# Layer-norm inverse roots computed on GpSimd instead of ScalarE, with a new instruction order, in a fused vision tower

## The chip, the core and the metric

The kernel runs on one core of a Trainium2 chip. The metric is the device time of one execution in microseconds; shorter is better.

## What is computed

A token-mixing block, an attention block and a mixture of experts, on 64 batches of 256 tokens with 256 channels. Cut to what matters:

```python
# token mixing (per batch n)
q, k, v = proj(Wq_w, Wq_b), proj(Wk_w, Wk_b), proj(Wv_w, Wv_b)
ew, ek = exp(w_bias * local_mask), exp(k)
y = sigmoid(q) * einsum('ts,nsd->ntd', ew, ek * v) / einsum('ts,nsd->ntd', ew, ek)
h = y @ out_w + out_b + flatten(x)
h = (h - mean(h)) * rsqrt(var(h) + 1e-05) * ln_g + ln_b              # norm 0
# attention on _layernorm(h), 16 heads of 16                         # norm 1
S = einsum('bhnd,bhmd->bhnm', Q, K) / 4
W_tau   = softmax(S)
W_sigma = 1 / ((1 + abs(S) / beta) ** 2 + t ** 2);  W_sigma /= W_sigma.sum(-1)
f = 0.5 * W_tau @ V + 0.5 * W_sigma @ V
y = f @ Wo.T + bo
h = h + x1 + ln_w * (y - mean(y)) * rsqrt(var(y) + 1e-05) + ln_b      # norm 2; x1 is _layernorm(h)
# experts on _layernorm(h): top 2 of 8, gelu between two products    # norm 3
h = h + experts(_layernorm(h))
```

## The kernel before

The program has two stages. The tower goes through 64 batches and writes, for each, the residual rows `h2`, the normalised rows `x2` and the slots of the tokens in the experts' tables; then `experts` gathers the rows, multiplies, and adds the results. The change touches the tower only.

The tower is a software pipeline written out by hand: each engine has a function `step(i, nb)` that lists what it does in step i, for batches i+3 (A), i+2 (B), i+1 (X), i (M), i-1 (C) and i-2 (D). `turns` runs the steps, the middle ones as a loop of eight steps a trip. An engine works through its list in order; `need` makes it wait for the semaphore of what a step reads or overwrites. Nothing else orders the engines.

What a batch goes through, by the names of the code: `kv`, `q_tok` (projections on TensorE into the bank `a_ps`), `ek_tile`, `ekv_tile`, `exp_minus_q`, `den`, `denominators`, `reciprocal`, `num`, `mixed_values`, `mix_out`; then `stats` 0, `rsqrt` 0, `normalise` 0, `mixer_norm` (GpSimd), `stats` 1, `rsqrt` 1, `normalise` 1, `x1_transposed`; `project` (q and k), `qk_bias`, and the split of q and k in three bf16 parts (`part_high`, `remainder`, `part_mid`, `part_low`). SyncE stores the parts (`store_qk`) and reads them back as stacked operands, nine DMAs into `q_stack` and `k_stack` (`load_stacks`, line 479; two buffers each, so a load waits until `shifted_scores 7` of the batch two before has read its buffer).

The attention: `max_scores` 0 to 15 (one per head, one bank `b_ps`) with `head_max` on VectorE between them, `max_parts`, `keep_busy` (eight products that nobody reads), `max_transposed`, ScalarE's `maxrow_copy` into `mrow` and its DMA into three rows of `q_stack` (`load_maxrow`, line 859). `shifted_scores 0` waits for that DMA; the eight `shifted_scores` (99 rows) feed `softmax_weights`, the eight `raw_scores` (96 rows) feed `magnitudes`, `polynomial` (GpSimd) and `cauchy_weights` (ScalarE), both lines at 636. Then `weighted`, `weighted_copy`, `weighted_transposed`, `norm_quad`, `f_transposed`, `y_proj`, `y_bias`, `stats`/`rsqrt`/`normalise` 2, `attention_norm` (GpSimd, writes `h2`), `stats`/`rsqrt`/`normalise` 3 (writes `x2`), `x2_transposed`, `logits`, `keep_logits`, and once in eight steps the choice and placing of the tokens.

`rsqrt` of each of the four norms is on ScalarE, lines 819 and 822: a logarithm of two variances per partition and an exponential with scale -0.5.

Of the kernel before, what the change touches and what calls it, by code (L numbers as in the profile page):

```python
# [12 lines left out]
ALU = mybir.AluOpType  # L13
# [188 lines left out]
def tower(nc, g):  # L202
# [10 lines left out]
    with ctx:  # L213
# [29 lines left out]
        eps = sb("eps", [P, 1])  # L243
        identb = sb("identb", [P, P], BF16)
# [95 lines left out]
        with nc.Block() as block:  # L340
# [55 lines left out]
            def _(dve):  # L396
                fills = [(zero_f, 0.0), (ones_b[:, :], 1.0), (eps[:, :], EPS), (one[:, :], 1.0), (filled[:, :, :], 0.0)]
# [54 lines left out]
        with nc.Block() as block:  # L452
            @block.sync
            def _(sp):
# [53 lines left out]
            def _(pe):  # L508
# [214 lines left out]
                def step(i, nb):  # L723
# [8 lines left out]
                    on(B, 2, den, 0)  # L732
                    on(M, 0, max_scores, 10)
                    on(B, 2, den, 1)
                    on(M, 0, raw_scores, 1)
                    on(M, 0, max_scores, 11)
                    on(C, -1, weighted_transposed, 1)
                    on(M, 0, max_scores, 12)
                    on(C, -1, shifted_scores, 6)
                    on(B, 2, num, 0)  # L740
                    on(B, 2, num, 1)
                    on(C, -1, weighted, 2, 0)
                    on(C, -1, weighted, 2, 1)
                    on(M, 0, max_scores, 13)
                    on(M, 0, raw_scores, 2)
                    on(C, -1, shifted_scores, 7)
                    on(C, -1, weighted_transposed, 2)
                    on(M, 0, max_scores, 14)
                    on(B, 2, mix_out, 0)
                    on(M, 0, max_scores, 15)  # L750
                    on(B, 2, mix_out, 1)
                    on(M, 0, keep_busy)
                    on(C, -1, weighted, 3, 0)
                    on(M, 0, raw_scores, 3)
                    on(M, 0, max_transposed)
                    on(C, -1, weighted, 3, 1)
                    on(X, 1, project_v)
                    on(A, 3, kv, 0)
                    on(D, -2, x2_transposed)
                    on(M, 0, raw_scores, 4)  # L760
                    on(M, 0, shifted_scores, 0)
                    on(D, -2, logits)
                    on(X, 1, max_scores, 0)
                    on(B, 2, x1_transposed)
                    on(M, 0, shifted_scores, 1)
                    on(X, 1, max_scores, 1)
                    if counted:
                        positions(counted, i + -2 if D else None)
                    on(C, -1, weighted_transposed, 3)
                    on(A, 3, kv, 1)  # L770
                    on(X, 1, max_scores, 2)
                    on(M, 0, shifted_scores, 2)
                    on(B, 2, project, 0, counted)
                    on(X, 1, max_scores, 3)
                    on(M, 0, raw_scores, 5)
                    on(M, 0, weighted, 0, 0)
                    on(X, 1, max_scores, 4)
                    on(M, 0, weighted, 0, 1)
                    on(M, 0, raw_scores, 6)
                    on(M, 0, shifted_scores, 3)  # L780
                    on(X, 1, max_scores, 5)
                    on(B, 2, project, 1)
                    on(A, 3, q_tok)
                    on(M, 0, weighted_transposed, 0)
                    on(X, 1, max_scores, 6)
# [15 lines left out]
            def _(act):  # L801
# [96 lines left out]
                def step(i, nb):  # L898
# [13 lines left out]
                    if D:  # L912
                        copy_out(i + -2, t_ps, f_t, "ft_full", "ft_ready", (("y_full", 0),))
# [817 lines left out]
```

## Time and profile before

| | |
|---|---|
| median of 3 runs | 4664.27 us |
| lowest, highest | 4656.8, 4665.7 us |
| profiled execution | 4653.29 us, of it 4651.5 us span |
| mean granted TensorE clock | 0.971 |
| tower | about 0 to 3080 us |
| experts | about 3080 us to the end |

In the profile, engines are PE (TensorE products), PEld (its weight loads), DVE (VectorE), ACT (ScalarE), POOL (GpSimd) and SP (SyncE, which issues DMAs); a q behind the name marks the issue of a DMA. "L610" is line 610 of the kernel. The share of busy time is read beside the waits: an engine may be busy less than another and still set the pace by what it waits for. Ends of products are modelled, so the distance from start to start says more than the duration.

### The profile page before, as it was taken

What the parts mean: (1) busy time and instruction counts of PE and PEld (TensorE: products, weight loads), DVE (VectorE), ACT (ScalarE), POOL (GpSimd) and SP (SyncE); (2) the same over time, 40 slices, a digit from 0 to 9 for tenths busy, and PEclk for the clock granted to TensorE, in tenths of its full rate; (3) what the DMA queues carried; (4) which work ended last, traced back from release to release, by engine and by line L of the source; (5) the groups of instructions that cost most, each with busy time, mean ns of one, the idle gap of its engine ahead of it and who ended that gap; (6) DMA issues with size and microseconds to landing.
All of it is one profiled execution on the core that took longest, in us unless ns stands there. A gap on an engine that the chain in (4) does not pass through costs nothing. (4 is left out here: it accounts for less than half of the span.)

```text
span 4651.5 us, 100497 instructions
## 1 busy us (share of the span) xinstructions
PE 4331.4 (93%) x33344; PEld 3425.5 (74%) x33408; DVE 3245.5 (70%) x6444; ACT 2925.1 (63%) x4250; POOL 2756.0 (59%) x2504
## 2 busy tenths in 40 slices
PE   5999999999999999999999999739999999999998
PEld 3677776666766766676766767429999999999997
DVE  3788888878887887887887788635555555555554
ACT  1899898888888988988888889722222222222221
POOL 3565566666666666666666666644555555555553
PEclk9999999999999999999999999869999999999999
DMA  3333333323332423242423233222323323322222
GB/s 102 66 80 67 76 67 73 79 61 75 66 79 61 83 58 80 62 81 57 84 65 75 61 79 71 42 75 46 64 45 63 62 44 63 54 54 45 45 46 32
DMA packets 182832, 300.94 MB, mean 65 GB/s; under 512 B 35301, under 2 KB 155367, under 8 KB 169063
## 3 DMA queue, kind: packets, MB, share of 16 engines
q1 hardware_dynamic: 121622, 224.34, 22.3%
q0 software_dynamic: 57344, 67.41, 9.0%
q10 hardware_dynamic: 3408, 3.67, 0.4%
q8 instruction: 216, 3.54, 0.4%
q14 instruction: 242, 1.97, 0.2%
HBM read 170.80 MB, written 123.21 MB: 63 GB/s over the span
## 5 line engine op out<-in xcount | busy, mean ns | idle before, releaser
L1628 ACT ACTIVATE h_f<-h_ps 128x512 f32<-128x512 f32 x512 | 305.5, 599 | 997.7 <-PE h_ps L1596 979.7
L1015 DVE TENSOR_REDUCE rmax<-b_ps 128x2 f32<-128x512 f32 x1024 | 702.8, 686 | 222.0 <-PE b_ps L610 216.6
L1531 POOL DMA_INDIRECT out<-eo,out_id x256 | 429.9, 1679 | 513.3 <-DMA out<-eo,out_id 318.8
L1039 DVE TENSOR_SCALAR z_sb<-raw_ps 128x1024 int32<-128x1024 int32 x512 | 624.0, 1219 | 58.9 <-PE raw_ps L636 38.9
L878 ACT ACTIVATE u_sb<-u_sb,one 128x1024 f32<-128x1024 f32 x512 | 588.8, 1150 | 97.0 <-POOL u_sb L1297 81.9
L1297 POOL TENSOR_TENSOR u_sb<-zb 128x512 f32<-128x512 f32 x512 | 533.1, 1041 | 120.2 <-POOL zb L1293 97.3
L1608 PE MATMUL o_ps<-w_hi,ht_hi 128*128 128x256 f32 x2048 | 581.2, 284 | 0.0
L1608 PE MATMUL o_ps<-w_lo,ht_hi 128*128 128x256 f32 x2048 | 576.2, 281 | 0.0
L1608 PE MATMUL o_ps<-w_hi,ht_lo 128*128 128x256 f32 x2048 | 576.2, 281 | 0.0
L866 ACT ACTIVATE p_sb<-sh_ps 128x1024 f32<-128x1024 f32 x512 | 520.2, 1016 | 68.0 <-PE sh_ps L636 68.0
L884 ACT ACTIVATE g_sb<-u_sb 128x1024 f32<-128x1024 f32 x512 | 541.8, 1058 | 29.9 <-PE pv_ps L650 2.9
L1293 POOL TENSOR_SCALAR zb<-z_sb,slope,offset 128x512 f32<-128x512 f32 x512 | 396.3, 774 | 168.0 <-DVE z_sb L1039 128.6
L610 PE MATMUL b_ps<-k_stack,q_stack 96*128 96x256 bf16 x2048 | 405.1, 280 | 76.8 <-DVE rmax L1015 66.6
L874 ACT ACTIVATE u_sb<-z_sb,offset,slope 128x512 f32<-128x512 f32 x512 | 416.9, 814 | 63.4 <-DVE z_sb L1039 63.4
L1673 DVE TENSOR_TENSOR eo<-o_ps,slots 128x512 f32<-128x512 f32 x128 | 88.5, 692 | 466.3 <-PE o_ps L1608 466.3
L1596 PE MATMUL h_ps<-xt_hi,w_hi 128*128 128x512 f32 x1024 | 404.7, 395 | 2.1 <-DVE xt_lo L1654 2.1
L1596 PE MATMUL h_ps<-xt_hi,w_lo 128*128 128x512 f32 x1024 | 405.6, 396 | 0.0
L1596 PE MATMUL h_ps<-xt_lo,w_hi 128*128 128x512 f32 x1024 | 404.4, 395 | 0.0
L636 PE MATMUL sh_ps<-q_stack,k_stack 99*128 99x256 bf16 x2048 | 319.7, 279 | 84.8 <-DMA q_stack<-mrow 72.2
L1608 PEld LDWEIGHTS o_ps<-w_hi,ht_lo 128*128 128x128 f32 x2048 | 385.6, 188 | 0.0
L1608 PEld LDWEIGHTS o_ps<-w_hi,ht_hi 128*128 128x128 f32 x2048 | 385.6, 188 | 0.0
L1608 PEld LDWEIGHTS o_ps<-w_lo,ht_hi 128*128 128x128 f32 x2048 | 385.4, 188 | 0.0
(172 smaller groups left out, 9667.8 us busy)
## 6 DMA issues: line engine op xcount, KB each, us to landing
qk_dram<-qkp SPq DMA_DIRECT2D x384, 128.0 KB
q_stack<-qk_dram SPq DMA_DIRECT2D x384, 128.0 KB
k_stack<-qk_dram SPq DMA_DIRECT2D x64, 384.0 KB
xb<-in_x SPq DMA_DIRECT2D x64, 256.0 KB, 4.0
k_stack<-qk_dram SPq DMA_DIRECT2D x64, 256.0 KB
x_dram<-x SPq DMA_DIRECT2D x64, 256.0 KB, 4.6
out<-h SPq DMA_DIRECT2D x64, 256.0 KB, 5.5
w_raw<-in_w_experts SPq DMA_DIRECT2D x7, 2048.0 KB, 8.0
```

Source lines behind the costliest of these rows:

```text
L610: mm = pe.matmul(b_ps[:, lt * 256:lt * 256 + 256], q_stack[b][0:SROWS, slot(h), lt * P:lt * P + P], k_stack[b][0:SROWS, slot(h), :], start ...
L866: act.activation(dst.rearrange("p j m n -> p (j m n)"), sh_ps[:, :, :, :].rearrange("p j m n -> p (j m n)"), ACT.Exp, scale=SC).then_inc(s ...
L874: act.activation(u_sb[b][:, 0, :], z_sb[b][:, 0, :], ACT.Square, scale=slope[:, h:h + 1], bias=offset[:, h:h + 1])\
L878: act.activation(u_sb[b][:, :, :].rearrange("p j n -> p (j n)"), u_sb[b][:, :, :].rearrange("p j n -> p (j n)"), ACT.Ln, bias=one[:, 0:1]) ...
L884: act.activation(dst.rearrange("p j m n -> p (j m n)"), u_sb[b][:, :, :].rearrange("p j n -> p (j n)"), ACT.Exp, scale=-1.0).then_inc(s["g ...
L1015: dve.tensor_reduce(rmax[:, slot(h), :], b_ps[:, :].rearrange("p (l m) -> p l m", l=2), AX, ALU.max)\
L1039: dve.tensor_scalar(z_sb[b][:, :, :].rearrange("p j n -> p (j n)").bitcast(I32), raw_ps[:, :, :, :].rearrange("p j m n -> p (j m n)").bitc ...
L1293: pool.tensor_scalar(zb[:, :], z_sb[b][:, 1, :], slope[:, h:h + 1], offset[:, h:h + 1], ALU.mult, ALU.add)\
L1297: pool.tensor_tensor(u_sb[b][:, 1, :], zb[:, :], zb[:, :], ALU.mult).then_inc(s["u_pool"], 1)
L1531: pool.indirect_dma_start(out=out, out_offset=bass.IndirectOffsetOnAxis(ap=out_id[q.b][:, j:j + 1], axis=0), in_=eo[q.b][:, j, :], in_offs ...
L1596: mm = pe.matmul(h_ps[f % 4][:, :], w[:, piece, col:col + P], v[q.b][:, dk, :], start=(dk == 0 and n == 0), stop=(dk == 1 and n == 2))
L1608: mm = pe.matmul(o_ps[:, j, :], v[q.b][:, f, j * P:j * P + P], w[:, piece, col:col + 256], start=(f == 0 and n == 0), stop=(f == fts - 1 a ...
```

## The change

`rsqrt` moves from ScalarE to GpSimd. There it is an addition of 1e-5 and a power of -0.5, both on two elements per partition; `half` is a new constant of -0.5. The lists of all five engines are written anew. The core of the diff, with the lists in which the prediction follows steps:

```diff
+        half = sb("half", [P, 2])
...
                 def step(i, nb):
+                    if has(i + -1, nb):
+                        store_h2(i + -1)
                     if has(i + 4, nb) and i.c + 4 >= 2:
                         load_x(i + 4)
                     if has(i + 2, nb):
                         load_stacks(i + 2)
+                    if has(i + 3, nb):
+                        store_qk(i + 3)
                     if has(i + -1, nb):
                         store_x2(i + -1)
-                    if has(i + -1, nb):
-                        store_h2(i + -1)
-                    if has(i + 3, nb):
-                        store_qk(i + 3)
...
-                def rsqrt(n, k, used, per):
-
-                    need(act, s[f"ag{k}"], n.before(2, 2))
-                    act.activation(lnv[k][:, :], mv[k][:, :, 1], ACT.Ln, bias=eps[:, 0:1]).then_inc(s[f"lv{k}"], 1)
-                    need(act, s[f"lv{k}"], n.before(1, 1))
-                    need(act, s[used], n.before(per))
-                    act.activation(rs[k][:, :], lnv[k][:, :], ACT.Exp, scale=-0.5).then_inc(s[f"rs{k}"], 1)
...
+                def rsqrt(n, k, used, per):
+                    need_alone(pool, passed["pool"], s[f"ag{k}"], n.before(2, 2))
+                    pool.tensor_scalar(lnv[k][:, :], mv[k][:, :, 1], EPS, None, ALU.add).then_inc(s[f"lv{k}"], 1)
+                    need_alone(pool, passed["pool"], s[f"lv{k}"], n.before(1, 1))
+                    need_alone(pool, passed["pool"], s[used], n.before(per))
+                    pool.tensor_tensor(rs[k][:, :], lnv[k][:, :], half[:, :], ALU.pow).then_inc(s[f"rs{k}"], 1)
```

TensorE's order around the row maxima. Before, a step has, from `shifted_scores 7` to `shifted_scores 0`:

```python
on(C, -1, shifted_scores, 7)
on(C, -1, weighted_transposed, 2)
on(M, 0, max_scores, 14)
on(B, 2, mix_out, 0)
on(M, 0, max_scores, 15)
on(B, 2, mix_out, 1)
on(M, 0, keep_busy)
on(C, -1, weighted, 3, 0)
on(M, 0, raw_scores, 3)
on(M, 0, max_transposed)
on(C, -1, weighted, 3, 1)
on(X, 1, project_v)
on(A, 3, kv, 0)
on(D, -2, x2_transposed)
on(M, 0, raw_scores, 4)
on(M, 0, shifted_scores, 0)
```

After:

```python
on(C, -1, shifted_scores, 7)
on(B, 2, mix_out, 1)
on(C, -1, weighted_transposed, 2)
on(M, 0, keep_busy)
on(D, -2, x2_transposed)
on(M, 0, max_transposed)
on(M, 0, raw_scores, 1)
on(D, -2, logits)
on(A, 3, kv, 0)
on(C, -1, weighted, 3, 0)
on(C, -1, weighted, 3, 1)
on(M, 0, raw_scores, 2)
on(M, 0, shifted_scores, 0)
```

ScalarE's list has, after: `weighted_copy 2` and `cauchy_weights 7` of C, the copy `x2_t` of D, `maxrow_copy`, `softmax_weights 7` of C, `cauchy_weights 0`, and so on; before, `maxrow_copy` followed `cauchy_weights 1` and the `rsqrt` of norms 0 and 3. GpSimd's list after: `residual` (B), `polynomial` 3 and 4 (M), `remainder`, `part_low` (B), `polynomial` 5, `rsqrt` 2 (C), `polynomial` 6, `attention_norm` (C), `polynomial` 7, `rsqrt` 3 (C), `rsqrt` 0 (A), `polynomial` 0 (X), `mixer_norm` (A), `polynomial` 1, `rsqrt` 1 (A), `polynomial` 2, `scatter`. On VectorE `y_bias` and norm 2 are now those of batch C, and `max_parts` follows `head_max 15` directly.

## Rows read from the trace of the kernel before

**Rows 1.** The page, part 1: busy us (share of the span) xinstructions

```profile
PE 4331.4 (93%) x33344; PEld 3425.5 (74%) x33408; DVE 3245.5 (70%) x6444; ACT 2925.1 (63%) x4250; POOL 2756.0 (59%) x2504
```

**Rows 2.** Windows: us, busy PE, PEld, DVE, ACT, POOL, clock, DMA share, GB/s

```profile
1340.50:1391.60 51.10, 45.69 (x401) 33.20 (x399) 40.61 (x91) 40.27 (x57) 30.32 (x28) 0.97 0.29 63
...
1437.30:1487.80 50.50, 47.15 (x369) 35.07 (x370) 36.60 (x75) 40.49 (x58) 30.39 (x29) 0.90 0.33 69
...
1532.00:1576.00 44.00, 42.45 (x369) 31.12 (x369) 36.31 (x74) 39.88 (x58) 30.34 (x28) 1.00 0.38 74
```

**Rows 3.** Waits of PE, 1000 to 2000 us: total us, times, longest

```profile
PE sh_ps L636 <- DMA q_stack<-mrow: 24.6, 20, 2.9
```

**Rows 4.** Timeline of PE in an ordinary step: start, us busy, instruction, [idle before]

```profile
1523.33 0.60 PE L636 MATMUL sh_ps<-q_stack,k_stack 99*128 99x256 bf16 x4
...
1524.20 0.38 PE L610 MATMUL b_ps<-k_stack,q_stack 96*128 96x256 bf16 x2
...
1526.52 1.00 PE L555 MATMUL a_ps<-xid,xb 65*128 65x64 f32 x8
...
1530.10 1.07 PE L650 MATMUL pv_ps<-p_sb,v_sb 128*32 128x256 f32 x16
...
1532.86 1.99 PE L598 MATMUL b_ps<-wva,x_t 128*128 128x256 f32 x8
1534.69 1.06 PE L518 MATMUL a_ps<-wkv_sb,xb 65*128 65x128 f32 x8
...
1536.03 0.60 PE L636 MATMUL raw_ps<-q_stack,k_stack 96*128 96x256 bf16 x4
1537.66 0.60 PE L636 MATMUL sh_ps<-q_stack,k_stack 99*128 99x256 bf16 x4 [1.03 <-DMA q_stack<-mrow]
1538.09 0.96 PE L691 MATMUL t_ps<-wg_sb,x_t 128*128 128x8 f32 x8
1538.90 0.38 PE L610 MATMUL b_ps<-k_stack,q_stack 96*128 96x256 bf16 x2
```

**Rows 5.** Timeline of ACT in the same step

```profile
1532.05 0.38 ACT L853 ACTIVATE mrow<-b_ps 48x256 bf16<-48x256 bf16 x1 [0.95 <-PE b_ps L623]
1532.46 0.75 ACTq L859 DMA_DIRECT2D q_stack<-mrow  x1
...
1536.73 0.59 ACT L828 ACTIVATE x_t<-t_ps 128x512 f32<-128x512 f32 x1
```

**Rows 6.** Timeline of SP in the same step: DMA issues

```profile
1524.10 2.77 SPq L479 DMA_DIRECT2D q_stack<-qk_dram  x6
1526.91 1.35 SPq L479 DMA_DIRECT2D k_stack<-qk_dram  x3
```

**Rows 7.** Timeline of SP in the 50.5 us step

```profile
1430.82 3.06 SPq L479 DMA_DIRECT2D q_stack<-qk_dram  x6
```

**Rows 8.** Timeline of ACT in the 50.5 us step

```profile
1437.76 0.75 ACTq L859 DMA_DIRECT2D q_stack<-mrow  x1
```

**Rows 9.** Timeline of PE in the 50.5 us step

```profile
1444.80 0.60 PE L636 MATMUL sh_ps<-q_stack,k_stack 99*128 99x256 bf16 x4 [2.87 <-DMA q_stack<-mrow]
...
1452.69 3.51 PE L590 MATMUL t_ps<-x_t,wqa 128*128 128x256 f32 x8
```

**Rows 10.** Timeline of ACT, last batch

```profile
3011.48 0.74 ACTq L859 DMA_DIRECT2D q_stack<-mrow  x1
```

**Rows 11.** Timeline of PE, last batch

```profile
3014.34 0.60 PE L636 MATMUL sh_ps<-q_stack,k_stack 99*128 99x256 bf16 x4 [0.34 <-DMA q_stack<-mrow]
```

**Rows 12.** Groups by line, 1000 to 2000 us: busy us, mean ns | idle before

```profile
L1297 POOL TENSOR_TENSOR u_sb<-zb 128x512 f32<-128x512 f32 x174 | 181.2, 1041 | 49.7 <-POOL zb L1293 44.3 <-ACT g_sb L884 5.4
...
L819 ACT ACTIVATE lnv<-mv,eps 128x2 f32<-128x2 f32 x88 | 25.0, 284 | 0.0
...
L822 ACT ACTIVATE rs<-lnv 128x2 f32<-128x2 f32 x88 | 18.0, 204 | 3.0
```

**Rows 13.** Groups by line of POOL, whole span, shapes kept apart

```profile
L1526 POOL COPY out_id<-slots 128x4 uint32<-128x4 uint32 x4 | 0.7, 187 | 7.0 <-DMA out<-eo,out_id 7.0
```

More of the change, by code:

```diff
@@ L750, in step @@
                     on(M, 0, max_scores, 15)
+                    on(M, 0, raw_scores, 0)
+                    on(C, -1, shifted_scores, 7)
                     on(B, 2, mix_out, 1)
+                    on(C, -1, weighted_transposed, 2)
                     on(M, 0, keep_busy)
+                    on(D, -2, x2_transposed)
+                    on(M, 0, max_transposed)
+                    on(M, 0, raw_scores, 1)
+                    on(D, -2, logits)
+                    on(A, 3, kv, 0)
                     on(C, -1, weighted, 3, 0)
-                    on(M, 0, raw_scores, 3)
@@ L755, in step @@
-                    on(M, 0, max_transposed)
                     on(C, -1, weighted, 3, 1)
[L757 to L760, printed above, removed]
+                    on(M, 0, raw_scores, 2)
                     on(M, 0, shifted_scores, 0)
[L762 to L765, printed above, removed]
@@ L766, in step @@
-                    on(X, 1, max_scores, 1)
                     if counted:
                         positions(counted, i + -2 if D else None)
+                    on(X, 1, project_v)
+                    on(M, 0, shifted_scores, 1)
+                    on(B, 2, x1_transposed)
                     on(C, -1, weighted_transposed, 3)
+                    on(M, 0, raw_scores, 3)
+                    on(M, 0, shifted_scores, 2)
+                    on(X, 1, max_scores, 0)
+                    on(B, 2, project, 0, counted)
@@ L770, in step @@
+                    on(X, 1, max_scores, 1)
                     on(A, 3, kv, 1)
                     on(X, 1, max_scores, 2)
-                    on(M, 0, shifted_scores, 2)
-                    on(B, 2, project, 0, counted)
+                    on(M, 0, raw_scores, 4)
+                    on(B, 2, project, 1)
                     on(X, 1, max_scores, 3)
+                    on(M, 0, weighted, 0, 0)
+                    on(M, 0, weighted, 0, 1)
+                    on(M, 0, shifted_scores, 3)
@@ L775, in step @@
+                    on(X, 1, max_scores, 4)
                     on(M, 0, raw_scores, 5)
-                    on(M, 0, weighted, 0, 0)
-                    on(X, 1, max_scores, 4)
-                    on(M, 0, weighted, 0, 1)
-                    on(M, 0, raw_scores, 6)
[L780 to L785, printed above, removed]
@@ L786, in step @@
-                    on(M, 0, raw_scores, 7)
-                    on(M, 0, shifted_scores, 4)
-                    on(C, -1, f_transposed, None if B else counted)
-                    on(X, 1, max_scores, 7)
+                    on(M, 0, weighted_transposed, 0)
+                    on(X, 1, max_scores, 5)
+                    on(C, -1, f_transposed, None if B else counted)
+                    on(A, 3, q_tok)
+                    on(X, 1, max_scores, 6)
+                    on(M, 0, shifted_scores, 4)
@@ L898, in step @@
                 def step(i, nb):
-                    A, B, X, M, C, D = (has(i + d, nb) for d in (3, 2, 1, 0, -1, -2))
+                    A, B, M, C, D = (has(i + d, nb) for d in (3, 2, 0, -1, -2))
                     choice = chosen_in(i, nb)
@@ L918, in step @@
+                    on(M, 0, softmax_weights, 0)
+                    on(C, -1, weighted_copy, 3)
                     if choice:
                         gate_odds(choice)
[L920 to L926 removed]
```

187 lines of the change are left out of this document (91 added, 96 removed).

## The prediction, made before the change was run

> **What bounds the kernel now.** I read the page first: TensorE (PE) is busy 93% of the span, ScalarE (ACT) 63% and GpSimd (POOL) 59% [rows 1]. The page's 40 slices show two stages, and the change touches only the first: the tower, 64 batches in a software pipeline, up to about 3080 us. Then I cut the tower into steps of one batch (from one copy `mrow` to the next) and asked for busy time, granted clock and length of each: an ordinary step takes 44.0 us at full clock, with PE busy for 42.5, ACT 39.9, DVE 36.3 and POOL 30.3 [rows 2]. So PE is the bound, and the eight small ScalarE operations that the change removes are not on it. Most steps are like it. Where a trip of the loop begins, a step takes 51.1 us, and at one place of the trip, in most trips, about 50 at a mean clock of 0.90 [rows 2].
>
> The waits of PE name what is left to win: most of its idle time is one wait a step, `shifted_scores 0` for the DMA that brings the row maxima into `q_stack` [rows 3]. The timeline of PE through an ordinary step shows it: the last work before it starts at 1536.03, takes 0.44 (the scores and the transposes, two such together, take 0.87 from 1523.33 to 1524.20), and the scores start at 1537.66: a hole of 1.19 us [rows 4]. The rest of the step is work, so no order of the instructions can bring a step under some 42.2 to 42.8 us, a gain of 3 to 4% of the tower at most.
>
> **When the row maxima land.** This decides the case, so I followed it through three queues. SyncE issues the nine loads of the next batch's stacks at 1524.10, 0.77 us after `shifted_scores 7` started (it frees the buffer) [rows 4, 6]. ScalarE issues the maxima at 1532.46, 8.36 us later [rows 5], and they land (the scores start) at 1537.66: 5.20 us after their issue, 13.56 after the first stack load. In the 50.5 us step the stack loads began at 1430.82 [rows 7], the maxima left at 1437.76, only 6.94 us later [rows 8], and landed at 1444.80 [rows 9]: 7.04 us after their issue, but 13.98 after the stack loads. Four further batches, the first one among them, whose maxima left 6.2 to 7.1 us behind the stacks landed 13.1 to 13.6 after them; the 50 or so that left at 8.3 landed at 12.8 to 14.3. The last batch has no stacks in flight, and its maxima, issued at 3011.48 [rows 10], landed at 3014.34 [rows 11]: 2.86 us. So while the stacks are on their way the landing hangs on their start and not on the issue of the maxima. All nine had been issued before the maxima left in each case (the last at 1526.91, done 1.35 later [rows 6]).
>
> **The change, part by part.**
>
> Rsqrt leaves ScalarE: 4 logarithms of 0.284 and 4 exponentials of 0.204 us, 1.95 us a step [rows 12]. They are hidden behind PE, which has 2.6 us more to do than ACT. Worth 0 on the path; what cover is lost elsewhere this pays.
>
> Rsqrt enters GpSimd: 4 additions and 4 powers on 2 elements. No row shows a power. The nearest is the copy of 4 elements, 0.187 us with its own line [rows 13]; the far end is the product of 512 elements per partition, 1.04 us [rows 12]. I take 0.19, since two elements are nearer to four, so 8 x 0.19 = 1.5 us a step, at most 8.3. With 30.3 us busy out of 44, POOL holds 1.5 us without trouble; at 8.3 its polynomials would come near the path. Behind each waiting rsqrt stand a polynomial (ScalarE's logarithm needs it) and the mixer's rows, and VectorE's normalisations wait for its result. A gain below zero is excluded: an added instruction on an in-order engine gives nothing back.
>
> PE's new order. The work between `shifted_scores 7` (starts the stack loads) and `shifted_scores 0` (needs the maxima) is what hides the landing. Before it is 1536.47 - 1523.33 = 13.14 us. The new order takes `max_scores 14`, `mix_out 0` and `max_scores 15` out of this stretch (1524.20 to 1526.52, 2.32 us), and `project_v`, now behind `shifted_scores 0` (1532.86 to 1534.69, 1.83 us). It puts in `logits` (1538.09 to 1538.90, 0.81 us), and the two raw scores in it are still two [all rows 4]. That leaves 13.14 - 2.32 - 1.83 + 0.81 = 9.80 us.
>
> Where the maxima leave. Behind `shifted_scores 7` come `mix_out 1`, a transpose, `keep_busy` and now `x2_transposed`: 0.87 + (1530.10 - 1526.52) = 4.45 us until that transpose starts [rows 4]. Its end 0.6 later frees ScalarE's copy `x2_t` (0.59 [rows 5]), which now stands ahead of `mrow`, and 0.41 after `mrow` starts the DMA leaves [rows 5]: about 6.0 us behind `shifted_scores 7`, so 5.3 behind the stack loads (0.77). These still wait for the same scores: SyncE now waits for `h2` and issues that store and `load_x` first, but I place `h2` (GpSimd's attention norm, behind polynomial 6) some 2 us before them. The nine loads are issued within 4.2 us, so they are still all ahead of the maxima.
>
> The new wait. Landing at 0.77 + 13.56 = 14.33 us after `shifted_scores 7`, against 9.80 us of work: a hole of 4.5 us in place of 1.2. Bounds: the longest latency from issue, 7.04, gives 6.0 + 7.04 - 9.8 = 3.2; 13.98 gives 5.0. Nothing is issued on PE past this wait, and `project_v`, the value bias, all `max_scores` of the next batch and `project` stand behind it.
>
> The clock. In the 50.5 us step the profile puts 2.87 us of idle before the scores, against 1.03 in an ordinary one; the step is 6.5 us longer, so 6.5 - 1.84 = 4.7 us are not the wait but half clock: the project that follows, 8 matmuls, takes 3.51 us at 1452.69, and the mean clock is 0.90 [rows 2, 4, 9]. A hole of 4.5 us is longer, and every step will have it. Part of the low period then falls in the hole itself, so I take 4.2 us a step, bounds 3 and 5.1 (a tenth of 50.5).
>
> All other moves (qk_bias and its splits a third of a step earlier, `y_bias` and its norm one batch earlier in the order, `residual`, `raw_scores 0`) are on ACT, DVE and POOL, or change places on PE at the same length. I cost them at nothing: in a step of 51 us these engines have 11 us or more of slack, which covers them. Were the hole small, this cover would be gone, and the chain scatter, residual, polynomials, remainder, `part_mid`, head maximum would cost up to 0.7 us a step (my walk of the orders).
>
> The sum: 44.0 - 1.2 + 4.5 + 4.2 = 51.5 us, 7.5 more than now. Of 64 steps the first and the last two have no stacks pair like this: 61 x 7.5 = 458. Five steps have part of it already (4 to 6.5 us each): -26. Net +432 on the profiled execution of 4653.3 us: 5085; the median run is 11 us above that execution, so 5095.
>
> **A rule that speaks against it.** The Trainium skill ("DMA: Bandwidth & Descriptors", section "Queues, rings and completion order") says that each DMA engine takes turns between the queues that have work, packet by packet. By that rule the few packets of the maxima would not wait for the stacks' end, and the latency from issue would not grow when they leave earlier; the rows above disagree (7.04 against 5.20 us), but none has an issue as early as the change's.
>
> **The rivals.**
> 1. Constant latency: the maxima land 5.2 us after their issue, whatever is ahead. Hole 6.0 + 5.2 - 9.8 = 1.4 us, no clock loss: a step of 44.2, up to 44.9 with the POOL chain. Time 4655 to 4700. For it: the uniform 5.2 of ordinary steps; against: five of five early issues. The rule above is this one.
> 2. Faster: the new order moves the `x2` and `h2` stores away from the maxima, and they land in 2.9 us as in the last batch: 6.0 + 2.9 = 8.9 < 9.8, no hole. It decides from a latency under 3.8 us on. A step of 42.8, and the four low-clock steps gone: 61 x -1.2 - 22 = -95, so 4570. Against: the stack loads themselves, issued just ahead [rows 6], stay ahead of the maxima, and the last batch, which shows 2.86, had none.
> 3. The hole is there but the clock is not lost: 3.3 x 61 = +201: 4865. Against: all five larger holes lost it.
> 4. The power is slow: over some 3.5 us each, POOL has more than 51 us to do and becomes the bound; above 5180.
>
> **How the numbers follow.** Forecast 0.60, rival 1 0.17, rival 2 0.12, rival 3 0.08, rival 4 0.03. The forecast's own range is 4945 (hole 3.2, clock 3) to 5180 (hole 5.0, clock 5.1). The range has to leave out rival 2, rival 4 and a little of rival 1: 4660 to 5180. A measurement here tells 0.2% from no change. Faster: rival 2 and 0.02 of rival 1, 0.14; within 0.2%: 0.06 of rival 1; slower the rest, 0.80.
>
> **What would show it.** PE's wait for the maxima grows from 24.6 us in 1000 [rows 3] to about 80; the DMA leaves 5.3 us after the stack loads and lands 13 to 14 after them; the granted clock of every step falls to about 0.9; ACT and DVE lose busy share. Landing 5 us after issue shows rival 1, under 3.8 rival 2. I am wrong if SyncE's stack loads come behind the maxima, since no row tells what then happens, or if waits for POOL, not for this DMA, lead PE's list.

## The result, and the profile after

The changed kernel takes 4945.3 us (median of 4 runs, 4938.9 to 4947.5) against 4665.0 of the kernel before on the same chip: a ratio of 1.060, 95% interval 1.058 to 1.062, or 280 us slower. The profiled execution took 4945.4 us.

The page of the changed kernel: span, busy times, and the group of the shifted scores (busy us, mean ns | idle before, and what ended most of it).

```profile
span 4943.7 us, 100996 instructions
...
PE 4412.9 (89%) x33344; PEld 3466.8 (70%) x33408; DVE 3262.9 (66%) x6445; ACT 2848.1 (58%) x3738; POOL 2996.5 (61%) x3016
...
L637 PE MATMUL sh_ps<-q_stack,k_stack 99*128 99x256 bf16 x2048 | 333.2, 288 | 211.8 <-DMA q_stack<-mrow 198.5
```

PE is at 89% where it was at 93% [rows 1]; ACT lost 77 us of work and POOL gained 240, far more than the 512 new small instructions at the forecast's 0.19 us would give (97). The shifted scores waited 198.5 us for the maxima; in the kernel before this wait was 72.2 us over the whole run.

Windows of the changed kernel, same columns as [rows 2]: an ordinary step, and the step that comes once in each trip of eight batches.

```profile
2022.40:2070.80 48.40, 43.81 (x366) 32.05 (x365) 36.83 (x74) 38.76 (x50) 33.89 (x36) 0.96 0.33 68
1450.80:1515.30 64.50, 49.02 (x400) 35.85 (x398) 40.33 (x92) 39.17 (x51) 34.21 (x37) 0.89 0.27 56
```

The ordinary step grew from 44.0 to 48.4 us at a clock of 0.96, and this other one from 51.1 to 64.5. I summed the steps of the tower, from the first issue of the maxima to the last: 2888.6 us before, 3178.3 after, so all but 2 us of the difference of the spans (292 us) lie there. Of these 290 us, 93 come from six steps only (305.8 to 398.6), 197 from the 57 others (3.5 each).

*The ordinary step.* SyncE, ScalarE and TensorE of the changed kernel (start, us busy, instruction, [idle before]):

```profile
2017.71 2.65 SPq L480 DMA_DIRECT2D q_stack<-qk_dram  x6
2020.41 1.35 SPq L480 DMA_DIRECT2D k_stack<-qk_dram  x3
```

```profile
2021.92 0.60 ACT L821 ACTIVATE x_t<-t_ps 128x512 f32<-128x512 f32 x1 [1.31 <-PE t_ps L567]
2022.42 0.36 ACT L846 ACTIVATE mrow<-b_ps 48x256 bf16<-48x256 bf16 x1
2022.81 0.76 ACTq L852 DMA_DIRECT2D q_stack<-mrow  x1
```

```profile
2026.57 0.61 PE L637 MATMUL raw_ps<-q_stack,k_stack 96*128 96x256 bf16 x4
2031.23 0.83 PE L637 MATMUL sh_ps<-q_stack,k_stack 99*128 99x256 bf16 x4 [4.05 <-DMA q_stack<-mrow]
2031.85 3.38 PE L599 MATMUL b_ps<-wva,x_t 128*128 128x256 f32 x8
2035.07 0.60 PE L637 MATMUL sh_ps<-q_stack,k_stack 99*128 99x256 bf16 x4
```

The stacks start at 2017.71, the maxima leave at 2022.81, 5.1 us later, and they land at 2031.23: 13.5 us after the stacks and 8.4 after their own issue. TensorE has nothing from 2027.01 to 2031.23, 4.2 us against 1.2. `project_v` then takes 3.22 us until the next start, against 1.83 in [rows 4]: half clock. With the scores' own 0.62 for 0.44 that is 1.6 us. The step adds up: 44.0 - 1.2 + 4.2 + 1.6 = 48.6.

The same step, cut in two: from `shifted_scores 7` to `shifted_scores 0`, and on to the next `shifted_scores 7`. First the kernel before, then the changed one (columns as in [rows 2]):

```profile
1523.33:1537.66 14.33, 13.25 (x108) 9.59 (x106) 12.09 (x31) 12.05 (x20) 9.95 (x11) 1.00 0.86 150
1537.66:1567.33 29.67, 29.20 (x260) 21.54 (x261) 24.18 (x43) 27.69 (x39) 20.40 (x19) 1.00 0.13 38
```

```profile
2016.93:2031.23 14.30, 10.12 (x92) 7.19 (x90) 9.94 (x27) 8.69 (x12) 9.55 (x13) 1.00 0.83 143
2031.23:2065.33 34.10, 33.82 (x276) 25.02 (x277) 26.89 (x48) 30.07 (x38) 24.24 (x24) 0.95 0.12 36
```

The first part ends with the landing and is as long as before. The whole loss stands in the second, 34.10 us against 29.67: it now holds the work that was taken out of the first, and it begins at half clock. Windows from the stacks' start on, and behind the scores:

```profile
2017.71:2028.70 10.99, 9.34 (x83) 6.42 (x83) 8.35 (x22) 7.91 (x10) 7.41 (x10) 1.00 1.00 164
2031.46:2034.85 3.39, 3.39 (x12) 2.70 (x10) 0.79 (x1) 1.51 (x2) 1.84 (x3) 0.50 0.02 5
```

For 11 us from the start of the stacks the core's 16 DMA engines are busy all the time (share 1.00). Behind the scores the granted clock is at half for 3.4 us, which costs 1.7.

*The step once a trip.* Waits of VectorE, then of TensorE, in 1450.8 to 1515.3 of the changed kernel (us in total, times, longest):

```profile
DVE payload L1105 <- DMA slot_dram<-payload,slot_u: 8.5, 1, 8.5
```

```profile
PE b_ps L611 <- DVE rmax L1004: 7.9, 2, 7.6
```

The timelines of VectorE and of GpSimd there:

```profile
1465.59 0.69 DVE L997 TENSOR_TENSOR v_sb<-b_ps,row_bv 128x512 f32<-128x512 f32 x1 [1.17 <-PE b_ps L599]
1474.78 0.19 DVE L1105 CAST payload<-tok_ids 128x32 uint32 x1 [8.50 <-DMA slot_dram<-payload,slot_u]
```

```profile
1467.29 1.09 POOL L1311 DMA_INDIRECT slot_dram<-payload,slot_u  x1 [0.17 <-issue]
...
1471.22 0.98 POOL L1311 DMA_INDIRECT slot_dram<-payload,slot_u  x1 [0.30 <-issue]
```

`gate` overwrites `payload`, so it waits until GpSimd's scatters have read it. The change moved `gate` in VectorE's list from behind `head_max` 2 to ahead of `head_max` 0. There it waits before any of the step's four scatters has been issued (1467.29 to 1471.22), and all `head_max` of the next batch stand behind it, with TensorE behind them.

*The roots.* Groups by line of GpSimd in the changed kernel, whole span, and VectorE's wait for them:

```profile
L1243 POOL TENSOR_TENSOR rs<-lnv,half 128x2 f32<-128x2 f32 x256 | 182.4, 712 | 59.8 <-POOL lnv L1240 54.5
...
L1240 POOL TENSOR_SCALAR lnv<-mv 128x2 f32<-128x2 f32 x256 | 57.6, 225 | 224.5 <-DVE mv L970 224.5
```

```profile
DVE x L977 <- POOL rs L1243: 111.7, 101, 2.1
```

A power takes 0.71 us on two elements per partition, the addition 0.23. VectorE's normalisation waits for it 101 times, 1.1 us on the mean. What these waits cost the kernel is another question (e4, e8, e9).

### The profile page after: what moved, and what is told of

Its sections match the earlier page's. It is cut to its first block and busy times, and to the rows that moved or that the text cites. A ratio compares the mean times of both kernels' runs of the same rounds, so it can differ in the third digit from the quotient of the medians.

```text
span 4943.7 us, 100996 instructions
## 1 busy us (share of the span) xinstructions
PE 4412.9 (89%) x33344; PEld 3466.8 (70%) x33408; DVE 3262.9 (66%) x6445; ACT 2848.1 (58%) x3738; POOL 2996.5 (61%) x3016
## 5 line engine op out<-in xcount | busy, mean ns | idle before, releaser
L637 PE MATMUL sh_ps<-q_stack,k_stack 99*128 99x256 bf16 x2048 | 333.2, 288 | 211.8 <-DMA q_stack<-mrow 198.5
L637 PEld LDWEIGHTS sh_ps<-q_stack,k_stack 99*128 99x128 bf16 x2048 | 190.3, 101 | 332.7 <-issue 275.3
```

The lines of the kernel that those rows point to most:

```text
L637: mm = pe.matmul(ps[:, j, mt, :], k_stack[b][0:nrows, slot(2 * pair + j), mt * P:mt * P + P], q_stack[b][0:nrows, slot(2 * pair + j), :], ...
```

## The experiments

The first four each undo one part of the changed kernel, or fill a hole in it.

**e1: the gate at its late place.**

```diff
-                    if counted:
-                        gate(counted, counted_last(i, nb), spent)
                     on(X, 1, head_max, 0)
...
-                    if counted:
-                        place(counted)
...
                     on(X, 1, head_max, 7)
+                    if counted:
+                        gate(counted, counted_last(i, nb), spent)
                     on(C, -1, y_bias)
                     on(B, 2, part_mid)
                     on(X, 1, head_max, 8)
+                    if counted:
+                        place(counted)
```

> The kernel after, with the gates' computation (its copy into payload waits until the scatter DMAs of the old payload have landed) moved on VectorE from before head_max 0 to behind head_max 7, and place behind head_max 8. Theory: six steps (one a trip) lose 8.5 us on VectorE to that wait, 7.6 of them on TensorE, and some clock behind it; moved behind the scatter they go. The six long steps of 61 to 69 us fall to about 54, and the time by 55 to 75 us, to 4870 to 4890. The hole before shifted_scores 0 (4.1 us) stays. Rival: the long steps are long because a trip of the loop begins there (7 us over in the kernel before too), and the wait only overlaps it: the time stays within 10 us of 4945.

Measured 4893.6 us (4888.8 to 4901.0), 1.050 [1.045, 1.055]: 52 us less than the changed kernel, a little under the 55 to 75 expected. The six steps fell from 398.6 to 348.6 us in sum, the other 57 stayed (2776.7 against 2779.8). So this wait is worth 50 us, and it is a cause on its own. The wait for the maxima was almost untouched, 191.0 us against 198.5.

**e2: the roots back on ScalarE, all else as changed.** The old `rsqrt` stands in ScalarE's list behind `cauchy_weights 7` (norms 3 and 0), behind `ek_tile 0` (norm 1) and behind `softmax_weights 5` (norm 2).

```diff
-                    pool.tensor_scalar(lnv[k][:, :], mv[k][:, :, 1], EPS, None, ALU.add).then_inc(s[f"lv{k}"], 1)
-                    pool.tensor_tensor(rs[k][:, :], lnv[k][:, :], half[:, :], ALU.pow).then_inc(s[f"rs{k}"], 1)
+                    act.activation(lnv[k][:, :], mv[k][:, :, 1], ACT.Ln, bias=eps[:, 0:1]).then_inc(s[f"lv{k}"], 1)
+                    act.activation(rs[k][:, :], lnv[k][:, :], ACT.Exp, scale=-0.5).then_inc(s[f"rs{k}"], 1)
```

> The kernel after in all its orders, but rsqrt back on ScalarE (logarithm and exponential), at places of ScalarE's list next to where the results are needed. Theory: where rsqrt runs costs nothing, since both engines have 10 us of slack in a step that TensorE and one DMA set: within 0.3% of 4945, and the hole before shifted_scores 0 stays at 4.1 us. Rival: four times 0.93 us of addition and power on GpSimd, and VectorE's 1.7 us wait for one of them, are on the path: 0.7 to 3.7 us a step less, 4710 to 4900.

Measured 4885.0 us (4881.4 to 4888.1), 1.047 [1.043, 1.053]: 60 us less than the changed kernel, more than the theory allowed and inside the range of the rival. In this run ScalarE is later: the maxima leave 6.5 us after the stacks instead of 5.1, and TensorE's wait for them is almost gone. Its waits over the whole run are others:

```profile
PE raw_ps L637 <- DVE z_sb L1040: 88.7, 65, 6.5
PE t_ps L567 <- DVE x L989: 49.6, 56, 10.0
```

and an ordinary step still takes 47.45 us at a clock of 0.93. So the hole before `shifted_scores 0` is not the only one that these orders hold: when it closes, the idle time moves ahead to `raw_scores`, which waits for VectorE to read the bank. The 60 us don't show by themselves that the roots cost this much on GpSimd: the half clock has moved with the idle time, from behind the scores to the stretch ahead of them, which the landing ends in any case (windows at e9).

**e3: `project_v` back ahead of the scores.**

```diff
                     on(M, 0, raw_scores, 2)
+                    on(X, 1, project_v)
                     on(M, 0, shifted_scores, 0)
-                    on(X, 1, project_v)
                     on(M, 0, shifted_scores, 1)
```

> The kernel after, with project_v (1.83 us) put back ahead of shifted_scores 0. Theory: the landing of the maxima hangs on the stack loads, 13.3 us behind them, so the hole shrinks by just the work put in, from 4.2 to 2.4 us, and TensorE's clock still falls in some steps: 1.8 to 3.0 us a step, 4765 to 4835. Rival: the maxima land a fixed 8.2 us after their issue because of what stands on ScalarE's side; then the same hole shrinks too, but its landing behind the stack loads is not what stays constant (this one is told apart in hold_stacks). Second rival: what follows (value bias, head maxima) was late anyway and the time stays: 4930 to 4950.

Measured 4908.2 us (4906.5 to 4909.6), 1.053 [1.048, 1.058], a gain of 37 us where 110 to 180 were expected. The waits of TensorE:

```profile
PE sh_ps L637 <- DMA q_stack<-mrow: 106.1, 49, 3.0
PE sh_ps L637 <- ACT p_sb L859: 63.1, 57, 1.1
```

The hole is cut to half, as expected, since the work ahead of it is 1.8 us longer. But with nothing between `shifted_scores 0` and 1, the second finds the only bank taken until ScalarE has read the first, 1.1 us in 57 steps: that is 63 us given back. Both orders around `project_v` pay.

**e4: the hole filled with multiplications without use.**

```diff
+                def fill_hole(n):
+                    need(pe, s["mt_ready"], n.before(1, 1))
+                    for k in range(17):
+                        pe.matmul(b_ps[:, :], identb[:, :], k_stack[n.par][:, 2 * (k % 8):2 * (k % 8) + 2, :], start=True, stop=True)
...
                     on(M, 0, raw_scores, 2)
+                    on(M, 0, fill_hole)
                     on(M, 0, shifted_scores, 0)
```

> The kernel after, with 17 more products that nobody reads (3.6 us, the form of keep_busy) in the hole before shifted_scores 0. They shorten nothing and only keep TensorE busy. Theory: 1.6 to 2 us of every step behind the hole are half clock; with the hole filled the clock stays at 1.00 and a step takes 46.7 in place of 48.4: 85 to 110 us less, 4835 to 4860. Rival: the half clock costs nothing because other engines are late then too: 4945, or longer if the products get in the way.

Measured 4873.8 us (4867.8 to 4893.3), 1.047 [1.041, 1.052]: 72 us less, for work that computes nothing (85 to 110 were expected). An ordinary step in its two parts, then on TensorE:

```profile
2010.12:2024.55 14.43, 13.63 (x107) 8.85 (x107) 10.09 (x27) 8.68 (x12) 9.83 (x13) 1.00 0.83 141
2024.55:2056.88 32.33, 32.04 (x276) 23.91 (x277) 26.89 (x49) 30.05 (x38) 25.00 (x24) 1.00 0.12 38
```

```profile
2020.41 3.62 PE L625 MATMUL b_ps<-k_stack,identb 128*128 128x512 bf16 x16
2024.55 0.60 PE L643 MATMUL sh_ps<-q_stack,k_stack 99*128 99x256 bf16 x4 [0.53 <-DMA q_stack<-mrow]
```

The maxima land no earlier (13.6 us after the stacks), and the clock is 1.00. The step of 46.8 is 44.0 with 4.2 in place of 1.2 (47.0). This measures the clock's part by itself: 48.4 - 46.8 = 1.6 us a step. The second part of the step is 32.33 us at full clock, still 2.7 above the 29.67 of the kernel before: that is the moved work (the forecast's figures give 2.32 + 1.83 - 0.81 = 3.34 for it).

The next three ask what the landing hangs on.

**e5 and e6: the transfer of the maxima in three parts**, on the changed kernel and on the one before (there the other DMAs' places are the old ones).

```diff
-                    act.dma_start(q_stack[n.par][SROWS:SROWS + NPART, :, :], mrow[:, :]).then_inc(maxrow_in[n.par], 16)
+                    for part in range(NPART):
+                        act.dma_start(q_stack[n.par][SROWS + part:SROWS + part + 1, :, :].rearrange("r h n -> r (h n)"),
+                                      mrow[nh * part:nh * part + nh, :]).then_inc(maxrow_in[n.par], 16)
```

> The kernel after, with the DMA of the row maxima (48 rows of mrow into three partitions of q_stack) cut into three, one for each part: 16 rows of mrow into one partition, the shape that the stack loads have. The same bytes; three issues of 0.75 us in place of one. Theory A, the landing waits its turn behind all that was issued before: they still land 13.3 us behind the first stack load, the hole stays at 4.1 us or grows with the two added issues: 4940 to 5000. Theory B, the landing is slow because this DMA has few rows at one side and so runs on few DMA engines, each with many packets that take turns with the stacks' packets: with three DMAs of the other shape the landing comes within 2 to 5 us of the last issue, the hole falls to 0 to 2 us and the clock stays: 4780 to 4860. The Trainium skill, page DMA: Bandwidth & Descriptors, section Why a DMA increments its semaphore by 16 and not by 1, speaks for B: the number of engines is the largest, up to 16, that divides the slowest dimension on both sides, which is 3 and 48 for the one DMA and 16 and 16 for each of the three.

> The kernel before, with the same cut of the maxima's DMA into three. Its hole is 1.2 us a step, and four steps lose 4 to 6.5 us by a later landing. Theory A (behind all that was issued): same as before or up to 1% slower by the issues, 4660 to 4700. Theory B (few engines): the hole goes, 64 x 1.2 and some 20 us of the four steps, less what the two added issues cost ScalarE: 4570 to 4620.

e5 took 4945.3 us (4940.8 to 4952.1), 1.061 [1.058, 1.065]: no change against the changed kernel. Its ScalarE and TensorE:

```profile
2018.23 1.82 ACTq L853 DMA_DIRECT2D q_stack<-mrow  x3
```

```profile
2021.18 1.94 PE L651 MATMUL pv_ps<-p_sb,v_sb 128*32 128x256 f32 x16 [1.13 <-ACT p_sb L861]
...
2026.79 1.03 PE L637 MATMUL sh_ps<-q_stack,k_stack 99*128 99x256 bf16 x4 [1.00 <-DMA q_stack<-mrow]
```

The stacks of this step started at 2013.13, so the maxima landed 13.66 us after them, in parts as they had whole. The spread over more DMA engines did come about, as far as the packets tell: the page counts 6288 on the queue that the maxima use, against 3408. That is 45 more a batch, and it fits one closing packet from each of 16 engines for each of the three DMAs, 48 in place of 3. It didn't help, so theory B is out. The 1.1 us that ScalarE is longer at issuing only moves the idle time forward. e6 took 4750.4 us (4749.4 to 4753.1), 1.019 [1.016, 1.023], with landings at 12.4 to 14.7 after the stacks: dearer than expected. TensorE waited 90.4 us for the maxima, against 72.2 in the kernel before, and the mean clock was 0.956, against 0.971; how the two added issues make this wasn't traced.

**e7: the stacks held until the maxima have landed** (changed kernel).

```diff
                     need_alone(sp, passed["sp"], s["raw_full"], (n + -1).before(8))
+                    if has(n + -1, nb):
+                        need_alone(sp, passed["sp"], maxrow_in[(n + -1).par], (n + -1).landed(16))
```

> The kernel after, with the stack loads held on SyncE until the maxima of the batch ahead have landed. No stack is in flight then when the maxima leave. Theory: they land 2.9 us after their issue as the last batch's did, the hole before shifted_scores 0 goes, but the stack loads start some 8 us later and max_scores 0 of the next batch, 4 to 5 us of work behind shifted_scores 0, waits for them instead: a hole of 7 to 9 us there, a step of 50 to 53 us, 5050 to 5200. Rival (the landing is slow for another reason, say the scatter's or the h2 store's DMAs): the latency stays at 5 to 8 us even without stacks in flight.

Measured 5083.1 us (5076.9 to 5087.6), 1.090 [1.087, 1.094]. Issues on ScalarE and on SyncE, and TensorE's waits:

```profile
2019.84 0.77 ACTq L854 DMA_DIRECT2D q_stack<-mrow  x1
```

```profile
2022.65 2.65 SPq L482 DMA_DIRECT2D q_stack<-qk_dram  x6
```

```profile
PE b_ps L613 <- DMA k_stack<-qk_dram: 312.6, 64, 6.7
```

SyncE goes on 2.8 us after the maxima left, so they had landed by then, as fast as in the last batch of the kernel before (2.86 us, [rows 10, 11]). With the same instruction in the same place, 2.8 us without the stacks in flight and 8.4 with them: the stacks make the latency, not the queue that issues it. The packets in the traces say where the time goes: in the changed kernel the first packet of the maxima runs 10.2 to 11.6 us after the start of the stacks, when these are nearly through, and here 1.4 us after the issue. So it is not only the semaphore that comes late. Why they get no turn among the stacks' packets isn't shown. The price is a new hole of 6.7 us at the next `max_scores 0`, which needs the stacks: the loads that delay the maxima can't simply go behind them.

**e8: the kernel before, with the roots alone on GpSimd**: `rsqrt` 2 behind polynomial 0, 0 and 3 behind polynomial 2, 1 behind polynomial 3, which goes ahead of the scatters.

```diff
                     on(X, 1, polynomial, 0)
+                    on(C, -1, rsqrt, 2, "yn_ready", 2)
                     on(C, -1, attention_norm, (ring + 3) % 4)
                     on(X, 1, polynomial, 1)
                     on(X, 1, polynomial, 2)
+                    on(A, 3, rsqrt, 0, "hn_ready", 2)
+                    on(C, -1, rsqrt, 3, "x2_ready", 2)
                     on(A, 3, mixer_norm)
+                    on(X, 1, polynomial, 3)
+                    on(A, 3, rsqrt, 1, "x1_ready", 2)
                     for n in scattered_in(i, nb):
                         scatter(n, block_of(n, nb))
-                    on(X, 1, polynomial, 3)
```

> The kernel before in its orders, with rsqrt alone moved to GpSimd, at places of its list next to where the results are needed (polynomial 3 moves ahead of the scatter, rsqrt 1 between the two). Theory: TensorE's order and the maxima's DMA set the step; rsqrt on GpSimd costs nothing or little: 4640 to 4720, with the hole before shifted_scores 0 at 1.2 us. Rival: in a step of 44 us GpSimd's 3.7 us more (four additions of 0.22 and powers of 0.71) and the longer way of the results make polynomials and normalisations late: 1 to 3 us a step, 4730 to 4850.

Measured 4761.5 us (4754.7 to 4765.0), 1.022 [1.019, 1.025]: with the roots' move, at these places, the old orders too lose 2%, as the rival had it. (Polynomial 3 moved with them; that wasn't tried alone.) VectorE's wait for the roots, and two steps in windows (an early one, and one in the main part of the tower):

```profile
DVE x L977 <- POOL rs L1243: 83.6, 65, 1.6
```

```profile
298.41:342.17 43.76, 42.47 (x374) 31.18 (x370) 36.71 (x74) 38.39 (x49) 30.10 (x33) 1.00 0.36 74
1904.65:1950.58 45.93, 42.90 (x374) 31.19 (x370) 36.09 (x74) 38.43 (x49) 34.13 (x37) 1.00 0.33 71
```

The early step, in which GpSimd does 30.1 us of work, is as long as before. The later one has the same TensorE work and 34.1 us on GpSimd, among it the scatters' issues, and is 2 us longer. In it most of GpSimd's instructions also stand 0.2 to 0.3 us apart, which in the early step they don't. That the roots cost where they meet a busy stretch of GpSimd fits this; which of the two differences does it wasn't tried.

The last four ask whether the parts add, and where the rest is.

**e9: e1 and e2 at once.** (Both edits as above.)

> The changed kernel with two parts undone at once: the gate of the counted batch and its placing back at their late place in VectorE's list, and the inverse roots back on ScalarE by logarithm and exponential, at the places that e2 had. Alone they gave -52 and -60 us. If they act at different places (the gate once a trip of eight batches, the roots in every step), they add: 4945 - 52 - 60 = 4833 (4820 to 4845). Rival: both removed waits of the same VectorE chain, and what is behind comes late next; then the pair is worth little more than one, 4870 to 4885.

Measured 4838.6 us (4834.3 to 4842.5), 1.035 [1.032, 1.038]: 107 us less than the changed kernel, against 52 + 60 = 112. They add. What stays is 165 us against the kernel before in the runs beside it (4673.9), 174 against its median in the result. An ordinary step in its two parts:

```profile
1559.20:1574.35 15.15, 13.24 (x92) 9.33 (x91) 10.00 (x26) 9.96 (x18) 6.77 (x7) 0.77 0.74 123
1574.35:1606.68 32.33, 32.04 (x279) 23.87 (x276) 26.40 (x48) 30.34 (x40) 23.68 (x22) 1.00 0.14 43
```

```profile
1566.46 1.02 PE L637 MATMUL raw_ps<-q_stack,k_stack 96*128 96x256 bf16 x4 [1.38 <-DVE z_sb L1040]
1568.84 2.05 PE L519 MATMUL a_ps<-wkv_sb,xb 65*128 65x128 f32 x8
```

```profile
1563.41 0.73 DVE L989 TENSOR_SCALAR x<-h,mv,rs 128x256 f32<-128x256 f32 x2 [2.54 <-ACT rs L823]
```

(windows, TensorE's timeline, VectorE's). TensorE is busy for 45.3 us instead of 42.4 to 42.5: behind a wait of 1.4 us for `z` it goes on at half clock (`kv` shows 2.05 us, in [rows 4] 1.06). VectorE came late to `z` because it had waited 2.5 us for norm 3's root, which e2's place in ScalarE's list makes late; in the changed kernel, with the root on GpSimd, the wait at this place of VectorE's list was 0.29 us. `raw_scores 1`, which the new order has right behind the transposes of the maxima, is what passes the delay on to TensorE.

But all this stands in the first part of the step, which the landing ends: it takes 15.15 us in place of 14.3, so wait and half clock together cost 0.8 us there. The second part is 32.33 us at full clock, as long as in e4. e4 has its roots on GpSimd and e9 on ScalarE, so in an ordinary step of these orders it makes no difference there which engine computes them. The 60 us of e2 are therefore for the most part the half clock, moved ahead of the scores: 1.8 us less in the second part, 0.8 more in the first, some 55 us in 57 steps. And of the 3.5 us that this step has over 44.0, 2.7 are the second part, the moved work.

**e10: e9 with the filler of e4.**

> As e9, with e4's 17 multiplications without use between the last piece ahead of shifted_scores 0 and the scores themselves. If e4's 72 us are clock that a hole at this place costs in every step, they come on top: about 4762. Rival, which I hold likelier: with the roots on ScalarE the idle time already stands mostly elsewhere (the raw scores' wait for z, e2), so a filler at this place finds less of a hole to fill: 4790 to 4825.

Measured 5013.1 us (4996.7 to 5030.4), 1.073 [1.069, 1.078]: 175 us more than e9, worse than both expectations. TensorE in the step whose stacks started at 1229.28:

```profile
1243.86 3.61 PE L625 MATMUL b_ps<-k_stack,identb 128*128 128x512 bf16 x16
1247.31 0.60 PE L643 MATMUL sh_ps<-q_stack,k_stack 99*128 99x256 bf16 x4
```

The filler starts 14.6 us after the stacks, when the maxima have landed. There is no hole here any more, so its 3.6 us are added to this step (51.15 against 47.48 in e9), and on the mean of the tower 2.6 to a step. The half clock stands ahead of the filler in this kernel (mean clock 0.82 from `shifted_scores 7` to the scores, 1.00 behind them), so there was none behind the scores to win back: e2 and e4 take away the same loss and don't add.

**e11: e9 with `project_v` ahead of the scores** (e3's edit).

> As e9, with project_v put back ahead of shifted_scores 0 (e3, -37 us alone). If the parts add: 4796. If the one bank of the shifted scores holds shifted_scores 1 until ScalarE has read the first, now with ScalarE 2 us a step busier, it gives nothing or loses: 4830 to 4860. Together the three undo what the change did to the roots, to the gate and to 1.8 of the 3.3 us ahead of the scores; what is still missing to 4665 would then be the other 1.5 us of that stretch and the other moves.

Measured 4871.6 us (4861.0 to 4879.2), 1.043 [1.040, 1.046]: 33 us more than e9. The second outcome, 12 us beyond its range, and its wait is there (the last line; 2.8 us in e9):

```profile
PE raw_ps L637 <- DVE z_sb L1040: 96.2, 76, 5.8
PE sh_ps L637 <- ACT p_sb L867: 63.9, 57, 2.0
```

**e12: the kernel before, its hole filled.**

```diff
+                def fill_hole(n):
+                    need(pe, s["v_ready"], (n + 1).before(1, 1))
+                    for k in range(8):
+                        pe.matmul(b_ps[:, :], identb[:, :], k_stack[n.par][:, 2 * k:2 * k + 2, :], start=True, stop=True)
...
                     on(M, 0, raw_scores, 4)
+                    on(M and X, 0, fill_hole)
                     on(M, 0, shifted_scores, 0)
```

> The kernel before, with 8 multiplications without use (0.85 us) in its 1.2 us hole ahead of shifted_scores 0, behind raw_scores 4. If the clock is lost only where the hole is about 3 us or more, ordinary steps, already at 1.00, gain nothing and a few steps gain 1 to 2 us each: 4645 to 4660, at most 0.4% faster. Rival: the wait of the filler for the value bias of the next batch delays it past the landing, or the maxima land before it ends: 61 steps by up to 0.5 us, 4670 to 4700.

Measured 4648.8 us (4643.8 to 4649.9), 0.995 [0.993, 0.997] of the kernel before: the only kernel here that is not slower. The 50.5 us step of [rows 2] and an ordinary one, then TensorE in the first:

```profile
1437.78:1482.97 45.19, 44.01 (x380) 31.88 (x374) 36.18 (x74) 39.96 (x57) 30.63 (x29) 1.00 0.37 77
1527.63:1572.04 44.41, 43.86 (x380) 31.95 (x374) 36.29 (x74) 39.84 (x57) 30.22 (x29) 1.00 0.37 73
```

```profile
1442.01 1.67 PE L624 MATMUL b_ps<-k_stack,identb 128*128 128x512 bf16 x7
1444.32 0.60 PE L642 MATMUL sh_ps<-q_stack,k_stack 99*128 99x256 bf16 x4 [0.64 <-DMA q_stack<-mrow]
```

The slow step lost 5.2 us. The maxima landed 0.9 us earlier there (13.1 us behind the stacks, against 13.98), so 4.3 us or more are the clock, and its low clock came from the hole. But the eight multiplications take 1.7 us and not the 0.85 that I had put: in ordinary steps they end after the landing and cost 0.4 to 0.5 us. In the two profiled executions the sums of the steps are therefore equal (2888.7 and 2888.6), and the spans differ by 5.7 us, so the half per cent that the timed runs show is not traced to a place. The profiled execution of the kernel before was one of its fastest (4653.3 us, clock 0.971); those that ran beside e12 took 4657.6 to 4686.9 us at 0.962 to 0.971, e12's 4643.8 to 4649.9 at 0.977 to 0.979. A filler of four would fit the 1.2 us hole; it wasn't tried.

## Why the prediction was right, and where it was wrong

The time lies in the range and the sign was right. It lies at the lower edge of the span of the likeliest case (4945 to 5180), 150 us under its 5095, and that it lies in it at all is partly luck. The terms:

- *The wait*: right. The maxima leave 5.1 us after the stacks (forecast 5.3), land at 13.5 after them (13.56), and the hole is 4.2 us (4.5, bounds 3.2 to 5.0). e7 shows that the stacks cause it. Rivals 1 and 2 asked for a landing at 5.2 and under 3.8 us after issue; 8.4 were measured.
- *The rule that spoke against it*: the Trainium skill ("DMA: Bandwidth & Descriptors", "Queues, rings and completion order") has each DMA engine take turns between queues, packet by packet. The prediction drew from it that the maxima would not wait for the stacks' end. That conclusion fails in this trace: 8.4 us behind them, 2.8 without them, 13.7 after their start when cut in three (e5), and no packet of the maxima in the first 10.2 us. Whether the packets got no turn or reached the engines late, the trace doesn't tell.
- *The clock, "4.2 us a step, bounds 3 and 5.1"*: this term failed. It is 1.6 us by the durations behind the hole and by e4's step. It had been read from one kind of step, the 50.5 us one, with the argument that a longer hole costs at least as much. That step has its clock at half for three times as long, behind a shorter hole (2.87 us of idle, [rows 9]):

```profile
1445.74:1455.96 10.22, 10.22 (x43) 8.65 (x43) 4.49 (x8) 7.03 (x9) 6.01 (x6) 0.50 0.01 2
```

So that step loses 5.1 us, and the changed kernel's step 1.7 behind 4.2 us of nothing. Why isn't settled. Rival 3, a hole without clock loss, would have had a step of 47.3; the measured 48.4 lies nearer to it than to 51.5.
- *"All other moves ... I cost them at nothing"*: failed. The stated slack of 11 us a step is a mean; `gate` waits at one place of one step in eight, with all `head_max` of the next batch behind it. The six steps with it gave 93 us of the 290, and e1 took 50 of them back. The prediction had asked what is queued behind `rsqrt` and not what is queued behind `gate`.
- *The power, "I take 0.19"*: 0.71 us, inside the bound of 1.04 but near its far end. "POOL holds it without trouble" held in the ordinary steps of the new orders, as far as e4 and e9 show it (second parts of 32.33 us with the roots on either engine); in the old orders it failed, since e8 costs about 99 us (4761.5 less 4662.0, the kernel before in its runs). POOL's busy share of 59% told neither. And ScalarE's relief was worth nothing, as forecast: the maxima leave earlier, into the same landing. The size given for rival 4, 3.5 us a power, does not follow from its own figures either: with four of them (51.5 - 30.3 - 0.8) / 4 is about 5.
- *"TensorE's changes of place at the same length"*: `raw_scores 1` behind the transposes waits for VectorE's `z` as soon as the other hole is gone (e2, e9, with a root that those two kernels have late). In the changed kernel no such wait led TensorE's list.

So the total came out near because an oversized clock term (2.6 us in 57 steps, 148 us) stood against a cause left out, the gate. Without the gate's loss the same kernel takes 4893.6 us (e1), under the whole span of the likeliest case and nearer to rival 3's 4865. What PE waits for the maxima per 1000 us rose to 60.1 and not to 80, and the clock of the steps is 0.96 and not 0.9.

The account of the 280 us: the gate is 52 (e1) and the half clock behind the hole 72 (e4); the two weren't undone together. For the other 156 no single run stands. By an estimate from the windows they are the work that now lies behind the scores, where no landing hides it: 2.7 us a step, 152 in 57 steps. e3 put 1.8 us of it back and took 92 us from the wait for the maxima, but its own new wait returned 63. The 60 us of e2 are not one more item, as they and e4's 72 are for the most part the same half clock.

## What to carry to other kernels

When a transfer's landing hangs on other transfers in flight, count the work between the start of those and its consumer: an earlier issue is worth nothing, and each piece of work taken out of that stretch is a hole. Idle time and half clock inside the stretch are hidden (0.8 us of them came through in e9), and behind it they are paid in full. Before an edit is costed at nothing, list for each moved instruction what it waits for and what stands behind it on its engine, in the rare steps too; a slack averaged over a step covers no wait at one place. Cut the step where the landing ends it and compare the parts: undoing a move shows what the whole step gains, and not that the moved instructions were its price (e2). A filler pays only in a hole that is there: the same 17 multiplications gave 72 us in one order and took 175 in the next.

## What the runs showed of the hardware that I had not expected

- A DMA of the maxima (24 KB) lands within 2.8 us of its issue alone (e7). With nine stack loads issued 5 to 8 us ahead of it on another queue it lands 12.3 to 14.5 us after their start, mostly 13 to 14, and in three parts 12.2 to 14.7 (e5, e6). Its first packet runs only when the 16 DMA engines, busy at a share of 1.00 for 11 us, are nearly through with the stacks.
- A power on GpSimd takes 0.71 us for 128x2 elements, three times an addition of the same size (0.23) and 2.5 times ScalarE's logarithm (0.284, [rows 12]).
- Idle time of 1.4 us in front of TensorE, with 0.47 us a little ahead of it, was followed by half clock for 6.8 us in e9, 2.9 us of idle by 10.2 us in the kernel before, and 4.2 us by only 3.4 in the changed one. The length of a hole alone didn't tell what it costs.
